# A drain on GpSimd between each four gathers and the next in the edge passes of a graph network

## The chip, the cores and the metric

The kernel runs on one core of a Trainium2 chip. Times are device microseconds of one execution; before the change the median of 3 runs is 4023.77 us.

## What is computed

Two graph layers over 6250 nodes with rows of 256 numbers and 100,000 edges sorted by their target node. Layer 0 is a GAT layer with 4 heads, followed by one head of dot-product attention; layer 1 is a GAT layer with 8 heads and two edge types, followed by a feed-forward block with 1024 hidden units. What the change touches is the sum over edges, which each of the three attentions does once:

```python
alpha = _segment_softmax(logits, dst, n)                            # layer 0, GAT
msg = h[src] * alpha[:, :, None]
x1 = jax.ops.segment_sum(msg, dst, num_segments=n)
...
logits2 = jnp.einsum('ec,ec->e', q[d2], k[s2]) * scale              # layer 0, attention
out = jax.ops.segment_sum(v[s2] * alpha2[:, None], d2, num_segments=n)
...
msg = xs_j * a[:, :, None]                                          # layer 1
out = jax.ops.segment_sum(msg, dst, num_segments=n)
```

`h[src]`, `k[s2]`, `v[s2]` and `xs_j = x_src[src]` take a row of a node table for each edge: these are the gathers.

## The kernel before

The program runs in blocks, with a barrier of all engines after each: constants, `visits_and_nodes_in` (first node block, and lists of edges), the edge pass "gat", `nodes_mid`, the edge pass "attn", `nodes_between`, the edge pass "typed", `nodes_ffn`. Every block ends with a drain on each engine, and the barrier at L83 brings two more.

**An edge pass** (`edge_pass`) goes through the edges in NT = 782 tiles of 128. For a tile, GpSimd issues one indirect DMA (L278) that fetches 128 rows of the node table, chosen by `m.src[:, t]`, into place `t % 44` of a ring `X` of 44 tiles (RING). Four tiles make a quarter, 11 quarters the ring. SyncE (L262 to L272) waits in order for the rows of quarter q (L268), tells the others with "arrived" (L269), and then waits until the quarter nine behind (LAG) is used up, which it tells GpSimd with "freed" (L271). GpSimd waits for "freed" ahead of a quarter once the ring is full.

The consumers work in visits (a tile together with a block of 128 target nodes), 16 visits to a batch, 55 batches. In gat and typed ScalarE copies the tails of the gathered rows (L330, waits for "arrived"), PE expands what the target nodes have to give (L427, L431) and transposes logits, VectorE computes logits, runs a chain of scans over a batch for the maxima (L559 to L610), scales the rows by their weights (L645, tells "scaled") and makes one-hot matrices (L633); PE sums the scaled rows by target with them (L464, "summed"), and VectorE adds the sums to the accumulator (L668). In attn VectorE computes dot products of gathered and expanded rows (L510), ScalarE makes the weighted one-hot matrices (L355, L363), and PE uses the gathered rows straight from the ring (L464).

Outside the passes GpSimd does small arithmetic (L837, L953, L1550, L1781 to L1786) and issues other DMAs: in the first block 14 indirect ones of 128 rows (7 at L956, 7 at L957), in `nodes_between` 49 stores at L1546 and three loads of weights at L1540 to L1542, in `nodes_mid` and `nodes_ffn` none. [...]

Of the kernel before, what the change touches and what calls it, by code (L numbers as in the profile page):

```python
# [33 lines left out]
QUARTER = 4  # L34
# [136 lines left out]
def edge_pass(nc, m, dram, ph):  # L171
# [75 lines left out]
    with ExitStack() as ctx:  # L247
# [12 lines left out]
        @block.sync  # L260
        def _(sp):
            for q in range(NTQ):  # L262
                f = q - LAG
                last = None
                if 0 <= f < NTQ - groups:
                    last = sp.value_load(m.index[64:65, f:f + 1], min_val=1, max_val=PAIR_END)
                sp.wait_ge(S[f"rows{q % groups}"], 16 * (q // groups * QUARTER + min(QUARTER, NT - q * QUARTER)))
                sp.sem_inc(S["arrived"], QUARTER)  # L268
                if last is not None:  # L269
                    sp.wait_ge(S["summed" if ph.dot else "scaled"], last)  # L270
                    sp.sem_inc(S["freed"], 1)  # L271

        @block.gpsimd
        def _(pool):
            for t in range(NT):
                if t >= RING and t % QUARTER == 0:
                    pool.wait_ge(S["freed"], t // QUARTER - groups + 1)
                pool.indirect_dma_start(X[:, t % RING, :], None, ph.table,  # L278
                                        bass.IndirectOffsetOnAxis(ap=m.src[:, t:t + 1], axis=0)).then_inc(S[f"rows{t // QUARTER % groups}"], 16)
# [1757 lines left out]
```

## Time and profile before

| | us |
|---|---|
| median of 3 runs (4022.15 to 4024.85) | 4023.77 |
| span of the profiled execution | 4831.1 |
| PE busy | 3023.5 (63%) |
| VectorE busy | 3082.1 (64%) |
| GpSimd busy | 2703.3 (56%) |
| ScalarE busy | 1461.7 (30%) |
| gathers at L278, three groups of 782 | 770.3, 741.1, 772.9 |

The profiled execution is longer than the timed ones by 807 us; times of single instructions come from it. PE, DVE (VectorE), ACT (ScalarE), POOL (GpSimd) and SP (SyncE) are the engines; a q behind a name is the engine's sequencer, whose instructions (drains, semaphore waits) don't count as busy. Lines are those of the kernel. In the groups of the page a row reads: line, engine, operation, written and read tensors, count, then busy us and mean ns of one, then idle us of the engine before them and what ended that.

### The profile page before, as it was taken

The page shows a single profiled execution, that of the slowest core. Times are in us where ns is not written, and L with a number is a line of the kernel's source. Part 1 is how long each engine was busy: PE and PEld are TensorE (multiplying, and loading weights), DVE is VectorE, ACT ScalarE, POOL GpSimd, SP SyncE. Part 2 cuts the span into 40 slices and gives each one's busy share as a digit, 9 for nine tenths or more (in the row PEclk, how much of TensorE's full clock was granted, in tenths as well). Part 3 has the DMA queues.
Part 4 walks back from the last instruction along what each step waited for, and adds up shares of the span by engine and source line. Part 5 has one row for each costly group of instructions (what it writes and reads, how often), then busy time and mean ns, then how long its engine had stood idle before and what let it go on. Part 6 is the DMA issues. An engine that isn't in the chain of part 4 may idle for free. (4 is left out here: it accounts for less than half of the span.)

```text
span 4831.1 us, 70737 instructions
## 1 busy us (share of the span) xinstructions
PE 3023.5 (63%) x14389; PEld 2152.2 (45%) x14389; DVE 3082.1 (64%) x9652; ACT 1461.7 (30%) x4590; POOL 2703.3 (56%) x2963
## 2 busy tenths in 40 slices
PE   5344455555557567777777778834555565656998
PEld 4233333333345344444445455523333343434998
DVE  6455666666667545555555556846666777778786
ACT  2222222222225434445545455500001011101333
POOL 3556665555550245666555552565666666653787
PEclk9667777777778877888888888967777777777999
DMA  4544444444432433333333343643444444443221
GB/s 135 150 120 132 132 134 130 131 134 130 127 112 89 131 94 107 111 110 109 104 102 110 104 113 96 209 134 106 121 122 125 117 123 124 120 121 86 68 71 53
DMA packets 290341, 561.56 MB, mean 116 GB/s; under 512 B 85318, under 2 KB 183278, under 8 KB 289998
## 3 DMA queue, kind: packets, MB, share of 16 engines
q0 software_dynamic: 115872, 326.30, 24.3%
q10 hardware_dynamic: 101462, 168.49, 11.4%
q1 hardware_dynamic: 72664, 63.00, 4.5%
q8 instruction: 118, 1.93, 0.2%
q14 instruction: 225, 1.84, 0.1%
HBM read 479.67 MB, written 77.89 MB: 115 GB/s over the span
## 5 line engine op out<-in xcount | busy, mean ns | idle before, releaser
L464 PE MATMUL psum<-big,onehots_or_distances 128*128 128x264 f32 (+2 forms) x5280 | 1889.5, 485 | 314.6 <-issue 143.2
L464 PEld LDWEIGHTS psum<-big,onehots_or_distances 128*128 128x128 f32 x5280 | 1065.1, 233 | 554.9 <-issue 266.0
L278 POOL DMA_INDIRECT big<-table_attn,src_by_edge x782 | 741.1, 948 | 751.2 <-SPq L271 343.3
L668 DVE TENSOR_TENSOR acc<-acc,psum 128x264 f32 (+2 forms) x1320 | 559.4, 424 | 872.7 <-remote 404.2
L278 POOL DMA_INDIRECT big<-table_gat,src_by_edge x782 | 770.3, 985 | 528.0 <-SPq L271 289.1
L278 POOL DMA_INDIRECT big<-table_typed,src_by_edge x782 | 772.9, 988 | 483.0 <-SPq L271 242.4
L427 PE MATMUL psum<-big,onehot_t 128*128 x2640 | 510.4, 308 | 245.1 <-issue 132.8
L447 PE MATMUL psum<-growth,ones 64*128 64x4 f32 (+2 forms) x330 | 89.5, 341 | 901.1 <-DVE growth L610 855.6
L510 DVE SCALAR_TENSOR_TENSOR dot_products<-psum,big 128x258 f32<-128x258 f32 x880 | 364.4, 421 | 421.2 <-PE psum L427 240.8
L645 DVE TENSOR_TENSOR big<-big,psum 128x512 f32<-128x512 f32 x880 | 594.3, 675 | 9.6 <-issue 0.5
L447 PEld LDWEIGHTS psum<-growth,ones 64*128 64x128 f32 (+2 forms) x330 | 74.8, 281 | 980.6 <-DVE growth L610 923.5
L427 PEld LDWEIGHTS psum<-big,onehot_t 128*128 128x128 bf16 x2640 | 271.0, 106 | 495.3 <-issue 361.1
L363 ACT ACTIVATE onehots_or_distances<-onehots_or_distances,weight,neg_weight 128x128 f32<-128x128 f32 x880 | 420.9, 478 | 0.0
L339 ACT ACTIVATE psum<-psum,first_hot 128x4 f32<-128x4 f32 (+1 forms) x110 | 26.4, 240 | 1297.9 <-DVE big L645 1023.5
L330 ACT ACTIVATE dot_products<-big 128x8 f32 (+1 forms) x880 | 155.8, 213 | 869.0 <-issue 811.4
L355 ACT ACTIVATE onehots_or_distances<-iota,tables 128x128 f32<-128x128 f32 x880 | 342.2, 389 | 249.0 <-PE psum L427 116.8
L633 DVE TENSOR_TENSOR onehots_or_distances<-iota,tables 128x512 f32<-128x512 f32 x440 | 300.0, 682 | 0.0
L1842 PEld LDWEIGHTS psum<-big 128*128 128x128 f32 x1568 | 183.9, 193 | 7.1 <-ACT big L1795 4.7
L1842 PE MATMUL psum<-big 128*128 128x128 f32 x1568 | 184.7, 276 | 3.6 <-ACT big L1795 3.6
L431 PEld LDWEIGHTS psum<-big 128*128 128x128 bf16 x1184 | 113.2, 102 | 157.8 <-issue 80.5
L1852 PE MATMUL psum<-big 128*128 128x256 f32 x784 | 177.2, 379 | 0.0
L1803 ACT ACTIVATE big<-psum,big 128x128 f32<-128x128 f32 x392 | 106.7, 383 | 228.5 <-PE psum L1842 228.5
(284 smaller groups left out, 4101.0 us busy)
## 6 DMA issues: line engine op xcount, KB each, us to landing
onehot_t<-onehots ACTq DMA_DIRECT2D x73, 512.0 KB
big<-visit_positions ACTq DMA_DIRECT2D x55, 512.0 KB
onehots<-big ACTq DMA_DIRECT2D x37, 512.0 KB
big<-onehots ACTq DMA_DIRECT2D x37, 512.0 KB
big<-in_x_dram SPq DMA_DIRECT2D x98, 128.0 KB, 2.7
big<-table_gat,src_by_edge POOLq DMA_INDIRECT x782
big<-table_attn,src_by_edge POOLq DMA_INDIRECT x782
big<-table_typed,src_by_edge POOLq DMA_INDIRECT x782
```

The costliest lines, as they stand in the source:

```text
L278: pool.indirect_dma_start(X[:, t % RING, :], None, ph.table, bass.IndirectOffsetOnAxis(ap=m.src[:, t:t + 1], axis=0)).then_inc(S[f"rows{t ...
L355: nc.scalar.activation(m.dist[:, v % 4, :], m.iota[:, :], ACT.Abs, scale=-1.0, bias=column(k, 0)[:, g:g + 1]).then_inc(S["distance"], 1)
L363: nc.scalar.activation(m.onehots[:, v % 8, :], m.dist[:, v % 4, :], ACT.Relu, scale=m.neg_weight[:, k % 2, g:g + 1], bias=m.weight[:, k % ...
L427: last = nc.tensor.matmul(ps[:, exp_banks[v % EB], 0:K], spreading, ph.tab[:, bass.ds(blk, 1), s, :].rearrange("p a k -> p (a k)"), start= ...
L447: nc.tensor.matmul(grow_ps, m.ones[0:R, :], m.growth[0:R, 0:H], start=True, stop=True)
L464: last = nc.tensor.matmul(sum_ps(w), onehot_at(v), rows, start=(v % 2 == 0), stop=(v % 2 == 1))
L510: nc.vector.scalar_tensor_tensor(m.junk[:, v % 3, 0:K], ps[:, exp_banks[v % EB], 0:K], 1.0, tile_at(places[v % G // 2], v, K), ALU.mult, A ...
L633: nc.vector.tensor_tensor(m.onehots[:, at:at + 4, :], m.iota[:, :].unsqueeze(1).to_broadcast([P, 4, P]), column(k, 0)[:, g:g + 4].unsqueez ...
L645: nc.vector.tensor_tensor(Y[:, at:at + 2, 0:D].rearrange("p a (h c) -> p a h c", h=H), rows, row_weights[:, g:g + 2, :].unsqueeze(3).to_br ...
L668: nc.vector.tensor_tensor(row, row, sum_ps(w), ALU.add).then_inc(S["added"], 1)
L1842: last = nc.tensor.matmul(ps[:, 2 + 2 * (p % 2) + f // 4, (f % 4) * P:(f % 4 + 1) * P], w1_t[:, c, f * P:(f + 1) * P], uT[:, p % 2, c * P: ...
L1852: last = nc.tensor.matmul(ps[:, 6 + p % 2, 0:D], g[:, p % 2, f, :], w2_t[:, f, :], start=(f == 0), stop=(f == FC - 1))
```

## The change

In `edge_pass` GpSimd executes a drain ahead of every quarter of four gathers but the first, before it waits for "freed". The drain carries no semaphore. That is 195 drains in each of the three passes.

```diff
         @block.gpsimd
         def _(pool):
             for t in range(NT):
+                if t and t % QUARTER == 0:
+                    pool.drain()
                 if t >= RING and t % QUARTER == 0:
                     pool.wait_ge(S["freed"], t // QUARTER - groups + 1)
                 pool.indirect_dma_start(X[:, t % RING, :], None, ph.table,
```

## Rows read from the trace of the kernel before

**Rows 1.** Windows of the three streams: stretch, its us, busy us of each engine.

```profile
145.00:1433.00 1288.00, 623.79 (x2726) 443.00 (x2727) 777.53 (x2197) 308.46 (x698) 770.30 (x782) 0.71 0.45 132
1643.80:2925.30 1281.50, 906.83 (x4439) 587.51 (x4440) 688.49 (x2969) 610.93 (x1821) 741.12 (x782) 0.82 0.38 107
3144.30:4389.80 1245.50, 677.95 (x2726) 451.11 (x2727) 850.53 (x2302) 123.67 (x588) 772.92 (x782) 0.72 0.43 121
```

**Rows 2.** Timeline of GpSimd at gat's start: start us, us, [idle before].

```profile
145.05 1.00 POOL L278 DMA_INDIRECT big<-table_gat,src_by_edge  x1 [10.43 <-POOLq L83]
146.36 0.95 POOL L278 DMA_INDIRECT big<-table_gat,src_by_edge  x1 [0.30 <-issue]
147.61 0.94 POOL L278 DMA_INDIRECT big<-table_gat,src_by_edge  x1 [0.30 <-issue]
148.85 0.95 POOL L278 DMA_INDIRECT big<-table_gat,src_by_edge  x1 [0.31 <-issue]
```

**Rows 3.** Waits of GpSimd in gat, attn and typed: us in total, times, longest.

```profile
POOL big L278 <- SPq L271: 289.1, 52, 7.9
...
POOL big L278 <- SPq L271: 343.3, 141, 26.1
...
POOL big L278 <- SPq L271: 242.4, 53, 7.8
```

**Rows 4.** Waits, whole span: the tail copies for "arrived".

```profile
ACT dot_products L330 <- SPq L268: 54.8, 15, 7.2
```

**Rows 5.** VectorE's groups in gat, attn and typed: the add at L668.

```profile
L668 DVE TENSOR_TENSOR acc<-acc,psum 128x264 f32 x411 | 173.1, 421 | 452.2 <-remote 404.2 <-issue 47.3 <-PE psum L464 0.6
...
L668 DVE TENSOR_TENSOR acc<-acc,psum 128x258 f32 x413 | 173.2, 419 | 82.7 <-PE psum L464 53.7 <-issue 20.2 <-DMA skip_rows<-big 6.9
...
L668 DVE TENSOR_TENSOR acc<-acc,psum 128x272 f32 x411 | 177.1, 431 | 324.1 <-DMA acc<-in_weights_dram,acc 259.6 <-issue 44.1 <-PE psum L464 20.3
```

**Rows 6.** Line L278: ns min/median/max, first and last start us.

```profile
L278 POOL DMA_INDIRECT big<-table_gat,src_by_edge x782: 940/946/1427, 145.1 to 1432.0; - x196
L278 POOL DMA_INDIRECT big<-table_attn,src_by_edge x782: 940/946/1102, 1643.9 to 2924.3; - x196
L278 POOL DMA_INDIRECT big<-table_typed,src_by_edge x782: 940/946/1446, 3144.4 to 4388.8; - x196
```

**Rows 7.** The last block's end: drain by its line, last operation by the timeline.

```profile
L1729 POOLq DRAIN  x1: 837/837/837, 4827.4 to 4827.4; - x1
...
4827.45 0.72 POOL L1786 TENSOR_TENSOR big<-big 128x256 f32<-128x256 f32 x1
```

**Rows 8.** The ends of gat, attn and typed: drains by line; gat's last gather.

```profile
L247 POOLq DRAIN  x1: 10667/10667/10667, 1430.3 to 1430.3; - x1
...
L247 POOLq DRAIN  x1: 11112/11112/11112, 2922.2 to 2922.2; - x1
...
L247 POOLq DRAIN  x1: 10672/10672/10672, 4387.2 to 4387.2; - x1
...
1431.96 0.95 POOL L278 DMA_INDIRECT big<-table_gat,src_by_edge  x1 [0.30 <-issue]
```

**Rows 9.** Line L268 on SyncE, told of rows: first and last start.

```profile
L268 SPq EVENT_SEMAPHORE  x588: 17/17/700, 151.7 to 4392.1; - x196
```

**Rows 10.** The first block's end: drain and DMAs by line, last operation by timeline.

```profile
L880 POOLq DRAIN  x1: 1932/1932/1932, 133.9 to 133.9; - x1
...
L957 POOL DMA_INDIRECT acc<-in_weights_dram,acc x7: 941/945/1008, 42.8 to 86.7; - x7
...
133.95 0.67 POOL L953 TENSOR_TENSOR big<-big,half 128x1 f32<-128x1 f32 x1 [0.42 <-DVE big L1127]
```

**Rows 11.** The end of nodes_between: the same three.

```profile
L1513 POOLq DRAIN  x1: 4303/4303/4303, 3134.3 to 3134.3; - x1
...
L1546 POOL DMA_DIRECT2D x_after_layer<-big x49: 582/584/609, 2984.9 to 3132.0; - x49
...
3133.27 0.56 POOL L837 TENSOR_TENSOR big<-big,half 128x1 f32<-128x1 f32 x1
```

## The prediction

> **What bounds the kernel now.** I read the views in this order: the groups of instructions by line, for what a gather costs; the busy time of each engine over the three gather streams (from a pass's first gather to its last); the waits of GpSimd; the timeline of GpSimd inside a stream; and last the drains that the program already holds at the end of its blocks.
>
> The three edge passes are most of the kernel: their streams cover 1288, 1281.5 and 1245.5 us, 3815 of the 4831.1 us of the profiled span [rows 1]. No engine is full there: PE is busy 624, 907 and 678 us, VectorE 778, 688 and 851 us, GpSimd 770, 741 and 773 us. GpSimd is closer to full than its busy time says. Inside a stream gathers follow each other at 1.25 us from start to start, 0.95 us of work and 0.30 us of dispatch [rows 2], so 782 gathers need 782 x 1.25 = 978 us of each stream whatever the rest does. What it waits for beyond that is "freed", the ring's space, told by SyncE: 289, 343 and 242 us [rows 3]. That is 1.2 to 1.8 us for each of the 195 places between two quarters. The other side hardly ever waits for rows: ScalarE's copies wait 54.8 us in 15 times for the arrival that SyncE tells [rows 4]. So in the profiled execution consumers set the pace, in the chain of one batch (shown by VectorE's add at L668, idle 452, 83 and 324 us before it [rows 5]), and GpSimd has a quarter of the stream to spare.
>
> **The profiled execution is not the timed one.** The span is 4831.1 us, the median 4023.77 us: 807 us are missing in the timed runs, and where they go decides this case. Two ends: taken off everywhere in proportion (x 0.833), the streams sum to 3178 us, 1059 each; taken off the streams alone, to 3008 us, 1003 each. GpSimd's 978 us may well not shrink: a gather takes 946 ns at the median in all three passes, busy or calm neighbours alike [rows 6]. The idle time before L668 sums to 859 us, about the 807 that are missing, and lies in the first and the third pass. Without it these two would be 1288 - 452 = 836 and 1245 - 324 = 921 us long, both under GpSimd's 978. I take it therefore that in the timed runs **gat and typed run at GpSimd's own pace**, and attn at something from 1052 us (3008 - 2 x 978) to 1199 us (1281.5 - 83). This is my choice, and it is not shown by a row.
>
> **The change part by part.** It adds one instruction, a drain ahead of every quarter but the first: t = 4, 8, ... 780, 195 in each pass and 585 in all, none of them moved past another queue. Nothing is removed. Behind it on GpSimd's queue stand the wait for "freed" and the next four gathers; behind these SyncE's wait for the quarter's rows, its "arrived" and, in SyncE's order, the "freed" of the quarter nine behind; behind "arrived" ScalarE's tail copies and PE's expansion of attn.
>
> What does a drain cost behind gathers? [...] After plain GpSimd arithmetic (last block) the drain ends 4827.4 + 0.84 = 4828.25, 0.08 us after the last operation (4827.45 + 0.72) [rows 7]: that is the **base**. After the 782 gathers of a pass the drain ends 1430.3 + 10.67 = 1440.97, and the last gather ended at 1431.96 + 0.95 = 1432.90: **8.07 us** later. The other two passes give the same: 2933.3 against 2925.25 and 4397.9 against 4389.75 [rows 8]. SyncE told of typed's last rows at 4392.1 [rows 9], so 5.8 of these 8 us come after everything had landed. After the first block, 14 indirect DMAs long before it (the last began at 86.7), the drain ends 133.9 + 1.93 = 135.85, 1.2 us after the last operation (133.95 + 0.67) [rows 10]. After the block between the layers, with 52 DMAs issued by GpSimd (49 at L1546 and 3 loads of weights), it ends 3134.3 + 4.30 = 3138.6, 4.7 us after the last operation (3133.27 + 0.56) [rows 11]. Less the base: 1.15 / 14 = 0.082 and 4.65 / 52 = 0.089 us for each DMA. [...] The first gather behind a drain took 1.00 us where the others take 0.95 [rows 2]: 0.05 us. The dispatch of 0.30 us is there today as well. Sum: 0.08 + 0.34 + 0.05 = **0.47 us a drain**, 195 x 0.47 = 92 us a pass. [...]
>
> [...]
>
> What lies on the path: GpSimd's need rises from 978 to 978 + 92 = 1070 us a stream. Gat and typed, at 978, go up by 92 each, 184 us. Attn at 1052 to 1199 goes up by 18 or not at all; the work that hides it there is the chain of distance, one-hot and dot product on ScalarE, VectorE and PE. Profiled, all of it would be hidden in gat and typed too: 0.47 is less than 1.2 to 1.8 us. [...] **Forecast: 4023.8 + 184 = 4208 us.** With the missing 807 us spread in proportion it is 3 x (1070 - 1059) = 33, 4057 us; with attn bound as well 4226 us.
>
> **The rivals.**
> 1. **The drain waits until its gathers have landed.** [...] At the start of gat the fourth gather ended at 148.85 + 0.95 = 149.80 and SyncE told of its rows at 151.7 [rows 2, 9]: 1.9 us, of which SyncE's own waking is a part; I take 1.6 to 1.9. A drain then costs 1.6 + 0.08 + 0.05 = 1.73 to 2.03 us, 337 to 396 us a pass, a need of 1315 to 1374 us, over every estimate of a stream: 3945 to 4122 less 3178 to 3008, so +767 to +1114, **4790 to 5140 us**. [...] Against it: the drain of 1.2 us, 47 us after its last DMA, shows a cost that is no landing.
> 2. **8 us whatever the number of gathers.** 195 x 8.07 = 1574, a need of 2552 us a stream, 7656 less 3178 to 3008: **8500 to 8670 us**. Against it: 1.2 and 4.7 us in the other blocks.
> 3. **The base alone.** 0.08 to 0.13 us, 16 to 25 us a pass, at GpSimd's pace in two passes: +31 to +50, **4055 to 4074 us**. Against it: the drains of the other blocks and of the passes [rows 8, 10, 11]. [...]
> 4. **Not slower: GpSimd is not the bound in the timed runs.** If its cadence shrinks without the profiler as the rest does (1.25 x 0.833 = 1.04 us, 814 us a stream of 1059), each quarter leaves 245 / 195 = 1.26 us, and a drain of 0.47 us is paid out of the wait for "freed": **4024 us**. It decides as soon as the drain costs less than that wait at every quarter. For it: the waits for "freed" and the few waits for rows [rows 3, 4]. Against it: 0.95 us of a gather is work of its own cores, and the same in three passes.
> 5. **Faster**, by gathers less bunched that leave the DMA engines to the other loads: no wait in the rows has a size that such a thing would take away, at most some 20 us, 4004 us.
>
> **How the numbers follow.** 0.47 us a drain at GpSimd's pace: 0.40. Landing: 0.22. Base alone: 0.10. Eight us: 0.07. Not slower, about 4024: 0.17. Faster: 0.04. The likeliest is 4208 us; its own range is 4057 to 4226. The range of 8 in 10 has to take in the not slower case and most of the landing case: 4016 to 5000 us leaves out rival 2, the faster case and the top of rival 1, some 0.18. A measurement of this kernel can tell 0.2%, 8 us, from no change. Slower by more than that are the forecast, the landing, the base and the 8 us, 0.79. Within it lies the not slower case but for a little, 0.16, and 0.05 are left for faster.
>
> **What the profile of the changed kernel would show.** 195 drains a pass at the new line, each ending some 0.4 us after the fourth gather's end (1.7 to 2.0 with rival 1, 8.1 with rival 2, 0.1 with rival 3). The start-to-start distance across a quarter at least 1.7 us where it is 1.25 now. GpSimd's waits for "freed" smaller by about 90 us a pass, and with rival 1 gone, replaced by ScalarE's, PE's and VectorE's waits for "arrived". [...] The profiled span would move less than the median. What would make it wrong: the choice that the timed runs are at GpSimd's pace, and the reading of three drains as a price per entry.

## The result, and the profile after

The changed kernel takes 5565.89 us (median of 4 runs, 5556.34 to 5569.69), the one before 4022.96 in the same comparison: a ratio of 1.3838, with a 95% interval of 1.382 to 1.3855. That is 1543 us more where 184 were forecast, and above the range. The sign was right, the size was not.

The profiled span is 5568.0 us, which this time agrees with the timed runs. Windows of the three streams, kernel after (stretch, its us, busy us of PE, PE's weight loads, VectorE, ScalarE and GpSimd, granted clock, share of the DMA engines, GB/s), to be held against [rows 1]:

```profile
144.80:1756.30 1611.50, 683.41 (x2788) 454.22 (x2788) 792.22 (x2244) 307.63 (x707) 762.70 (x782) 0.67 0.37 105
1954.00:3456.20 1502.20, 983.37 (x4524) 654.63 (x4524) 723.18 (x3025) 625.67 (x1856) 739.74 (x782) 0.81 0.32 92
3658.50:5142.60 1484.10, 697.10 (x2788) 457.29 (x2788) 862.18 (x2351) 117.71 (x597) 755.05 (x782) 0.69 0.37 102
```

The streams cover 4597.8 of 5568.0 us. Nothing but the drains was added to any engine; the same work is spread thinner.

Waits, kernel after, whole span (us in total, times, longest), against [rows 3, 4]:

```profile
ACT dot_products L332 <- SPq L268: 2626.2, 391, 12.5
POOL big L280 <- SPq L271: 1691.9, 548, 5.8
...
PE psum L429 <- SPq L268: 498.5, 175, 12.4
```

ScalarE waited 54.8 us for rows in the profile of before, 1465.5 in a second profile of the same kernel (experiment e9), and now waits 2626.2: the consumers starve, and the gathers set the pace. GpSimd's 1691.9 us look like waiting for "freed", in 548 of 585 places. The timeline shows that they are not. Timeline of GpSimd in gat, kernel after (start us, us, [idle before]), and under it the drain and SyncE's telling of these rows, by line (ns min/median/max, start):

```profile
910.47 0.94 POOL L280 DMA_INDIRECT big<-table_gat,src_by_edge  x1 [2.71 <-SPq L271]
911.72 0.95 POOL L280 DMA_INDIRECT big<-table_gat,src_by_edge  x1 [0.30 <-issue]
912.97 0.95 POOL L280 DMA_INDIRECT big<-table_gat,src_by_edge  x1 [0.30 <-issue]
914.22 0.94 POOL L280 DMA_INDIRECT big<-table_gat,src_by_edge  x1 [0.30 <-issue]
917.89 0.94 POOL L280 DMA_INDIRECT big<-table_gat,src_by_edge  x1 [2.73 <-SPq L271]
...
L277 POOLq DRAIN  x1: 5464/5464/5464, 911.7 to 911.7; - x1
...
L268 SPq EVENT_SEMAPHORE  x1: 17/17/17, 917.0 to 917.0; - x1
```

Read it step by step. GpSimd's sequencer reaches the drain at 911.7, while the quarter's second gather begins, so the drain's 5.46 us lie mostly beside gathers. It ends at 911.7 + 5.46 = 917.16. The fourth gather ended at 914.22 + 0.94 = 915.16: the drain ends **2.0 us after it**, and 0.2 us after SyncE told of the rows (917.0). The next gather starts 0.73 us after that, at 917.89; between gathers of a quarter it is 0.30. SyncE's "freed", to which the row gives the idle time, is told at 917.04, 0.07 us after the rows and 0.12 ahead of the drain's end, so it is merely the last semaphore event that the profile saw; by the program's count (`t // QUARTER - groups + 1`, with LAG 9) the "freed" that GpSimd needs there is one that SyncE tells after the rows of the quarter before. From start to start across the quarter it is 3.67 us, where it was 1.25 [rows 2].

Line L280 and the drains, kernel after, in gat (the DMA's time runs from issue to landing), against [rows 6, 8]:

```profile
L280 POOL DMA_INDIRECT big<-table_gat,src_by_edge x782: 940/946/1666, 144.8 to 1755.3; - x196
...
DMA to landing us min/median/max: 2.7/2.8/6.5
...
L277 POOLq DRAIN  x585: 5121/5544/8521, 146.1 to 5133.9; - x195
...
L247 POOLq DRAIN  x1: 4517/4517/4517, 1754.3 to 1754.3; - x1
```

A gather still takes 946 ns, and lands 2.8 us after its start, 1.85 us after its end. The drain at the end of the pass comes down from 8.07 to 1754.3 + 4.52 - (1755.3 + 0.95) = 2.57 us behind the last gather.

Over all 585 drains, worked out from the starts and ends in the trace: from the last gather's end to the drain's end at least 1.93 us, 2.04 at the median, 2.35 in the mean; from there to the next gather 0.73. Held against the moment at which the last of the quarter's rows had landed (the last update of their semaphore by the DMA engines), the drain ends 0.20 us later, 0.200 to 0.206 in all 585 places, while the landing itself came 1.73 to 4.85 us after the gather's end. The drain's end follows the landing. Instead of the 0.30 us of before, 2.35 + 0.73 lie between the quarters: **2.78 us more, of which 1.84 are an ordinary landing, 0.20 from the landing to the drain's end, 0.31 the landings that come late, and 0.43 the restart**. 585 x 2.78 = 1626 us. The streams grew from 3027.5 us (profile below, experiment e9) to 4597.8, by 1570; 47 of the other 56 us are gathers that take less long (2304.8 us of work before, 2257.5 after). The rest of the kernel went from 991.3 to 970.2 us: the consumers have less left to do when the last gather is over (VectorE reaches its drain at L247 behind attn 40.3 us after that gather in e9, and 26.9 us after it now). GpSimd's shorter drains at the ends of passes have no part in it: in e1 below they still end 8.07 us behind the last gather, and its rest is 971.1 us. Together +1549 between the two spans, against +1543 between the medians.

### The profile page after: what moved, and what is told of

Read it like the earlier page. It is cut to its first block and busy times, and to the rows that moved or that the text cites. A ratio compares the mean times of both kernels' runs of the same rounds, so it can differ in the third digit from the quotient of the medians.

```text
span 5568.0 us, 71322 instructions
## 1 busy us (share of the span) xinstructions
PE 3134.2 (56%) x14389; PEld 2204.6 (40%) x14389; DVE 3096.1 (56%) x9652; ACT 1453.5 (26%) x4590; POOL 2676.3 (48%) x2963
## 3 DMA queue, kind: packets, MB, share of 16 engines
q8 instruction: 118, 1.93, 0.1%
## 5 line engine op out<-in xcount | busy, mean ns | idle before, releaser
L466 PE MATMUL psum<-big,onehots_or_distances 128*128 128x264 f32 (+2 forms) x5280 | 1981.8, 504 | 24.9 <-ACT onehots_or_distances L365 9.5
L280 POOL DMA_INDIRECT big<-table_attn,src_by_edge x782 | 739.7, 946 | 960.2 <-SPq L271 547.6
L280 POOL DMA_INDIRECT big<-table_gat,src_by_edge x782 | 762.7, 975 | 858.8 <-SPq L271 631.1
L466 PEld LDWEIGHTS psum<-big,onehots_or_distances 128*128 128x128 f32 x5280 | 1080.8, 240 | 192.4 <-DVE onehots_or_distances L635 31.0
L280 POOL DMA_INDIRECT big<-table_typed,src_by_edge x782 | 755.1, 966 | 741.7 <-SPq L271 513.2
L444 PE MATMUL psum<-ident,logit 128*64 128x128 f32 (+2 forms) x165 | 64.3, 390 | 1482.8 <-DVE logit L553 811.6
L332 ACT ACTIVATE dot_products<-big 128x8 f32 (+1 forms) x880 | 156.9, 213 | 2677.4 <-SPq L268 2626.2
L429 PE MATMUL psum<-big,onehot_t 128*128 x2640 | 553.8, 330 | 512.3 <-SPq L268 498.5
L444 PEld LDWEIGHTS psum<-ident,logit 128*64 128x64 f32 (+2 forms) x165 | 22.3, 135 | 1536.1 <-DVE logit L553 837.2
L429 PEld LDWEIGHTS psum<-big,onehot_t 128*128 128x128 bf16 x2640 | 295.9, 114 | 777.8 <-issue 661.5
L525 DVE TENSOR_TENSOR raw<-dot_products,psum 128x64 f32<-128x64 f32 x55 | 14.4, 262 | 763.6 <-ACT dot_products L332 763.6
L522 DVE TENSOR_TENSOR dot_products<-dot_products,psum 128x256 f32<-128x256 f32 x55 | 23.2, 421 | 566.4 <-ACT dot_products L332 566.4
L433 PEld LDWEIGHTS psum<-big 128*128 128x128 bf16 x1184 | 139.1, 125 | 233.0 <-issue 167.9
```

Of the source, the lines that this page charges most:

```text
L280: pool.indirect_dma_start(X[:, t % RING, :], None, ph.table, bass.IndirectOffsetOnAxis(ap=m.src[:, t:t + 1], axis=0)).then_inc(S[f"rows{t ...
L332: nc.scalar.activation(tails_at(k)[:, g:g + 2, :], twins_at(places[g // 2], D, D + T), ACT.Copy).then_inc(S["tails"], 1)
L429: last = nc.tensor.matmul(ps[:, exp_banks[v % EB], 0:K], spreading, ph.tab[:, bass.ds(blk, 1), s, :].rearrange("p a k -> p (a k)"), start= ...
L466: last = nc.tensor.matmul(sum_ps(w), onehot_at(v), rows, start=(v % 2 == 0), stop=(v % 2 == 1))
```

## The experiments

What stood open after the result: whether the 2.04 us are a wait for the landing or the drain's own work, and how the two combine; where the restart comes from; whether a price per DMA exists at all; and whether GpSimd really set the pace before.

**e1: wait for the quarter's rows instead of draining.** If the drain only waits for the landing, a semaphore wait for the same landing costs nearly the same.

```diff
             for t in range(NT):
+                if t and t % QUARTER == 0:
+                    r = t // QUARTER - 1
+                    pool.wait_ge(S[f"rows{r % groups}"], 16 * (r // groups + 1) * QUARTER)
                 if t >= RING and t % QUARTER == 0:
```

> In place of the drain GpSimd waits for the semaphore of the quarter it has just issued, until its rows have landed. Landing theory (the drain costs what the landing takes, and a restart of 0.73 us): the wait costs the same landing, 1.84 us after the fourth gather's end, but the next gather starts 0.26 us after it, as behind every other wait. The distance across a quarter falls from 3.73 to 3.05 us, 585 x 0.68 = 398 us less than the changed kernel: 5150 to 5200 us. Theory that the drain's time is its own work and only happens to be as long as the landing: the same here, since the wait has the landing anyway. Theory that the loss is made by the drain alone, and that a landing would be hidden: near the kernel before, under 4200 us.

5187.97 us, ratio 1.2889 (1.2867 to 1.291). Timeline of GpSimd and SyncE's row by line:

```profile
903.98 0.95 POOL L281 DMA_INDIRECT big<-table_gat,src_by_edge  x1 [0.30 <-issue]
907.04 0.95 POOL L281 DMA_INDIRECT big<-table_gat,src_by_edge  x1 [2.10 <-SPq L271]
...
L268 SPq EVENT_SEMAPHORE  x1: 17/17/17, 906.8 to 906.8; - x1
```

The same place without a drain: the rows are told of 1.87 us after the fourth gather's end (904.93), and the next gather starts 0.24 us later. So some 1160 of the 1543 us are what one pays for waiting for the landing, and 378 us, 0.65 a quarter, belong to the drain itself: 0.49 of slower restart (0.73 against 0.24), and 0.16 of the 0.20 us by which the drain ends behind the landing.

**e2: wait for the rows, then drain.** With the landing taken out of it the drain shows its own time.

```diff
+                if t and t % QUARTER == 0:
+                    r = t // QUARTER - 1
+                    pool.wait_ge(S[f"rows{r % groups}"], 16 * (r // groups + 1) * QUARTER)
+                    pool.drain()
```

> The same wait for the rows, and then the drain. Landing theory: the drain finds everything landed and costs 0.1 us, or 0.08 + 4 x 0.085 = 0.42 us if there is a price for each entry, and the restart of 0.73 us: 3.9 to 4.2 us across a quarter where the changed kernel has 3.73, so 5680 to 5860 us. Theory of own work of 2 us: 0.95 + 1.84 + 0.26 + 2.0 + 0.73 = 5.8 us across a quarter, near 6770 us.

5648.96 us, ratio 1.4048 (1.4007 to 1.4088), and in the trace (timeline, then the drains by line):

```profile
904.15 0.95 POOL L282 DMA_INDIRECT big<-table_gat,src_by_edge  x1 [0.30 <-issue]
908.04 0.95 POOL L282 DMA_INDIRECT big<-table_gat,src_by_edge  x1 [2.94 <-issue]
...
L279 POOLq DRAIN  x585: 364/364/382, 152.0 to 5218.8; - x195
```

This is close to the number that the prediction had (0.42): behind landed rows the drain takes **0.364 us**, 0.04 + 4 x 0.082 with the price per gather of e5 below, at the median of 585 and 0.382 at most. It did not take 2 us, so the 2.04 us of the changed kernel are not the drain's own work. And this kernel is only 83 us slower than the changed one, 0.14 a drain. The drain's end lies 0.39 us behind the landing here (0.41 at most in 585 places), and 0.20 us there. (The 0.19 us of difference would be 109 us in all; landings that came 0.05 us earlier in the mean here take some 30 of them back.) The time lay 30 us below the landing theory's range, which took the whole price as added.

**e3 and e10: other work instead of a drain.** Kernel before, with one GpSimd operation of some 0.6 us (0.56 to 0.6) between quarters, and with two. If GpSimd sets the pace in the timed runs, each shows at once; if it has a quarter of the stream to spare, as the profile of before read, neither does.

```diff
+                if t and t % QUARTER == 0:
+                    for i in range(1):
+                        f = t // QUARTER * 2 + i
+                        nc.gpsimd.tensor_tensor(m.filler[:, f:f + 1], m.ones[:, 0:1], m.half[:, :], ALU.pow)
                 pool.indirect_dma_start(X[:, t % RING, :], None, ph.table,
```

(e10: `range(2)`.)

> The kernel before, with one small operation of GpSimd (a power of one column, 0.67 us in the first block) between each four gathers and the next; it has no DMA and nobody waits for it. Theory that in the timed runs GpSimd's own pace of 978 us a stream sets the passes: the streams of before are 4023 - 973 (what is not stream in the changed kernel) = 3050 us, 116 us over 3 x 978, a room of 0.2 us a quarter; 585 x 0.75 - 116 = 323 us more, 4300 to 4380 us. Theory that the consumers set the pace in the timed runs as they do in the profiled one, with 1.2 us or more of room: no change, 4023 us within 10 us.

> The kernel before with two powers of one column between each four gathers and the next. One cost 262 us in all, 0.45 us a quarter. Theory that GpSimd sets the pace from end to end: the second costs its whole 0.56 to 0.6 us and a dispatch of under 0.1 us, 585 x 0.6 to 0.65 = 350 to 380 us more, 4640 to 4670 us. Theory that consumers set it in part: less than 300 us more.

4288.16 us, ratio 1.065 (1.0632 to 1.0668), and 4630.05 us, ratio 1.1521 (1.15 to 1.1541): +262 for the first, +342 for the second. Each is a little below the number expected. Timeline of GpSimd, e3:

```profile
905.13 0.96 POOL L282 DMA_INDIRECT big<-table_gat,src_by_edge  x1 [0.30 <-issue]
906.23 0.56 POOL L281 TENSOR_TENSOR filler<-ones,half 128x1 bf16<-128x1 f32 x1
906.97 1.00 POOL L282 DMA_INDIRECT big<-table_gat,src_by_edge  x1 [0.18 <-issue]
```

Nothing absorbs even the first 0.45 us a quarter. In the timed runs GpSimd has no slack at all.

**e9: the kernel before, profiled once more.** The prediction assumed that the first profiled execution, 807 us longer than the timed ones, had its extra time in the consumers.

> The kernel before once more, for its profile. Theory that the 807 us by which its profiled execution was longer came from the taking of that one profile (the profiled executions of all changed kernels so far last as long as their timed ones): a span of 4010 to 4030 us, streams of 1000 to 1030 us each, GpSimd's distance across a quarter 1.25 us nearly everywhere and waits for freed under 30 us a pass. Theory that a profile always costs this kernel 800 us, since its gathers leave no gap: a span near 4830 us again, with waits for freed of 240 us and more.

4020.65 us. Windows of its three streams, columns as above, and under them ScalarE's wait for rows and what GpSimd waited for in gat:

```profile
146.40:1171.80 1025.40, 670.28 (x2771) 449.43 (x2772) 785.63 (x2228) 309.14 (x705) 778.83 (x782) 0.76 0.58 166
1372.70:2351.90 979.20, 798.13 (x4456) 543.06 (x4456) 702.00 (x2983) 603.05 (x1826) 741.20 (x782) 0.94 0.50 140
2566.50:3589.40 1022.90, 684.07 (x2769) 449.72 (x2769) 859.48 (x2332) 120.14 (x595) 784.81 (x782) 0.78 0.53 148
...
ACT dot_products L330 <- SPq L268: 1465.5, 377, 12.5
...
  issue: 231.2, 759
  SPq L271: 15.2, 22
```

Attn's stream is 979 us, where 782 x 1.25 gives 978; gat and typed lie 45 us above it, most of that in gathers of 1.2 to 1.6 us. GpSimd waits 15.2 us for "freed" in gat, not 289 [rows 3], and ScalarE waits 1465.5 us for rows, not 54.8 [rows 4]. Those two groups told of one unusual execution: this one is as long as the timed runs, and the first was not.

**e4, e6 and e8: other distances between drains.** A drain at every 8th, 44th and every single gather.

```diff
+                if t and t % 8 == 0:
+                    pool.drain()
```

(e6: `t % 44 == 0`; e8: `if t:`.)

> The drain only ahead of every second quarter, 97 in a pass. Landing theory: each drain costs as much as now, 2.84 us in the mean over the streams (4598 - 2934 = 1664 us for 585): 2934 + 291 x 2.84 + 973 = 4730 us, the distance across a drain 3.7 us at the median as now. Theory that a drain's price is set by the number of gathers behind it: eight gathers, up to twice the price, 3.7 + 2.4 = 6.1 us across a drain and up to 5566 us in all; with 0.085 us an entry beside the landing no difference from the first.

> The drain only ahead of each 44th tile, 17 in a pass, 51 in all. Theory that the list of entries is worked off while the last gathers are landing: 44 x 0.083 = 3.7 us, longer than the landing of 2.0 us, so 3.7 us behind the last gather and 5.4 us across the drain, 51 x 4.1 = 211 us more than GpSimd's pace: 4180 to 4240 us. Theory that list and landing add up: 5.6 us behind the last gather, near 4320 us. Theory that it is the landing alone: 2.05 us behind the last gather, near 4130 us.

> The drain ahead of every tile, 781 in a pass. Landing theory: each gather waits out its own landing, 0.95 + 1.95 + 0.73 = 3.63 us from start to start, 3 x 782 x 3.63 + 973 = 9490 us. Theory of a price that goes with the number of gathers behind a drain: a quarter of the change's price each, the same total as the changed kernel, 5566 us.

4899.43 us, ratio 1.2165 (1.2144 to 1.2186); 4256.48 us, ratio 1.0592 (1.0573 to 1.061); 9680.24 us (one run). From the last gather's end to the drain's end it is 1.91 us at the median with one gather since the last drain, 2.04 with four, 2.23 with eight, 3.76 with 44. Drains of e8; e6's in gat behind the 176th gather, with the telling of its rows and the gathers around it; and the same behind the 220th gather, whose rows came late:

```profile
L277 POOLq DRAIN  x2343: 2686/3072/6687, 146.3 to 9248.5; - x196
...
L277 POOLq DRAIN  x1: 12081/12081/12081, 376.1 to 376.1; - x1
...
L268 SPq EVENT_SEMAPHORE  x1: 17/17/17, 386.4 to 386.4; - x1
...
382.95 1.38 POOL L280 DMA_INDIRECT big<-table_gat,src_by_edge  x1 [0.30 <-issue]
388.95 0.94 POOL L280 DMA_INDIRECT big<-table_gat,src_by_edge  x1 [4.63 <-issue]
...
L277 POOLq DRAIN  x1: 15732/15732/15732, 438.5 to 438.5; - x1
...
L268 SPq EVENT_SEMAPHORE  x1: 17/17/17, 452.4 to 452.4; - x1
...
446.77 0.95 POOL L280 DMA_INDIRECT big<-table_gat,src_by_edge  x1 [0.30 <-issue]
454.99 0.95 POOL L280 DMA_INDIRECT big<-table_gat,src_by_edge  x1 [7.27 <-issue]
```

The first e6 drain ends at 376.1 + 12.08 = 388.18, 3.85 us after its gather's end (384.33) and 1.8 us after SyncE told of the rows. The second ends at 438.5 + 15.73 = 454.23, 6.5 us after its gather's end (447.72), and again 1.8 us after the telling. If the drain took the longer of the landing and of 44 x 0.082 + 0.04 = 3.65 us (the price of e5 below) and no more, it would have ended soon after the telling, near 4.9 us.

The trace says the same of every drain. Its end lies 1.83 to 1.85 us behind the landing in all 51 places of e6, whether that landing took 1.79 or 5.06 us; 0.36 to 0.37 us behind it in all 291 of e4; 0.20 to 0.21 in all 585 of the changed kernel; 0.07 to 0.08 in all 2343 of e8. With 44, 8, 4 and 1 gathers since the last drain these four lie within 0.01 us of 0.04 us and **0.041 us for each gather**, half of the 0.082 us that e5 measures behind landed rows, and it is **added to the landing**. The earliest landings of e6 show another bound: in three places the rows land 1.79, 1.80 and 1.80 us after the gather's end, and the drain ends 3.645 us after it in all three, the least of the 51; 44 x 0.082 + 0.04 is 3.65. At the ends of the passes of the kernel before, the landing takes 2.33 to 2.58 us and the drain ends 8.07 to 8.08 us after the gather's end, as 98 x 0.082 + 0.04 gives (for the 98 see e5), where 2.58 + 98 x 0.041 + 0.04 is 6.6. My estimate from these numbers, for a drain that GpSimd reaches before its gathers end: with n gathers counted it ends at the later of two times, 0.04 + 0.041 n us after the landing and 0.04 + 0.082 n us after the last gather's end. What the drain does in this time no run here shows.

All three were slower than expected, by 16 to 190 us. The sums of e6 and e8 had too little for late landings. That of e4 set out from 2934 us of streams where e9 has 3027, and had 2.84 us a drain where the trace has 2.71 in the mean (2.23 at the median) and 0.43: 291 x 3.14 = 914, against +873 measured.

**e5: a curve of one drain's work.** Nine drains a pass, each behind landed rows, with 4 to 172 gathers since the last. The whole price per gather lies in the drain's own time here.

```diff
+                if t in (4, 12, 28, 60, 124, 204, 300, 428, 600):
+                    r = t // QUARTER - 1
+                    pool.wait_ge(S[f"rows{r % groups}"], 16 * (r // groups + 1) * QUARTER)
+                    pool.drain()
```

> Nine drains a pass instead of 195, ahead of tiles 4, 12, 28, 60, 124, 204, 300, 428 and 600, each behind a wait until the rows of the quarter before it have landed, so that nothing of a landing is in the drain's own time. Between them lie 4, 8, 16, 32, 64, 80, 96, 128 and 172 gathers. Theory of a price for each entry of a list, with a limit near 94 to 96: 0.03 + 0.083 n, that is 0.36, 0.69, 1.36, 2.7, 5.3, 6.7, 8.0 and from there on 8.0 us. Theory that a drain behind landed gathers costs 0.36 us whatever their number: 0.36 nine times. In all some 110 us for the drains, 60 us for 27 landings and 20 us for restarts by the first theory: near 4200 us.

4200.15 us (one run). The drains of gat by line, behind 4, 8, 16, 64, 80, 96, 128 and 172 gathers:

```profile
L279 POOLq DRAIN  x1: 382/382/382, 152.9 to 152.9; - x1
L279 POOLq DRAIN  x1: 696/696/696, 165.5 to 165.5; - x1
L279 POOLq DRAIN  x1: 1344/1344/1344, 188.6 to 188.6; - x1
...
L279 POOLq DRAIN  x1: 5264/5264/5264, 321.7 to 321.7; - x1
L279 POOLq DRAIN  x1: 6571/6571/6571, 437.8 to 437.8; - x1
L279 POOLq DRAIN  x1: 7877/7877/7877, 573.5 to 573.5; - x1
L279 POOLq DRAIN  x1: 4284/4284/4284, 752.1 to 752.1; - x1
L279 POOLq DRAIN  x1: 7877/7877/7877, 989.2 to 989.2; - x1
```

A straight line up to 96, of (7.877 - 0.382) / 92 = **0.0815 us a gather**. Then it misses the plateau that I expected: 128 gathers take 4.284 us, what the line gives for 52, and 172 take 7.877, what it gives for 96. 76 are missing in both cases. The same holds of 106 by the line after 182 gathers, at e5's ends of passes (8.71 us behind the last gather), and of the 8.07 us after 782 [rows 8]: the line gives 98, which is 782 less nine times 76. From which number on they are missing, and why, no run here shows.

**e7: an operation behind the drain.** Is the restart the gather's own preparation, which another operation would cover?

```diff
+                if t and t % QUARTER == 0:
+                    pool.drain()
+                    f = t // QUARTER
+                    nc.gpsimd.tensor_tensor(m.filler[:, f:f + 1], m.ones[:, 0:1], m.half[:, :], ALU.pow)
```

> The changed kernel with the power of one column behind each drain, ahead of the next gather. Alone in the kernel before it cost 0.48 us a quarter. Theory that the 0.73 us from a drain's end to the next gather are the gather's own preparation, which the queue does ahead of time in a stream and can do beside another operation: the power runs in them and adds 0.2 us or less a quarter, 5566 + 585 x 0.2 = at most 5690 us. Theory that the engine is held up as a whole after a drain: 0.6 us more a quarter, 5850 to 5930 us.

5660.67 us, ratio 1.4087 (1.4046 to 1.4127), 95 us above the changed kernel, 0.16 a quarter, for an operation of 0.56. Timeline:

```profile
901.82 0.56 POOL L279 TENSOR_TENSOR filler<-ones,half 128x1 bf16<-128x1 f32 x1 [3.85 <-issue]
902.55 0.99 POOL L282 DMA_INDIRECT big<-table_gat,src_by_edge  x1 [0.18 <-issue]
```

By the trace's starts and ends the drain ends 0.10 us before the operation starts. The operation fits into the 0.73 us: its end at 902.38 is 0.66 after the drain's, and the gather starts 0.17 later. An arithmetic operation thus starts 0.10 us behind a drain, in all 585 places, and a gather 0.73, or 0.18 at the median behind an operation that has run since the drain. That the gather has something to prepare ahead of its recorded start, some 0.55 us of it beside the operation, is my estimate from 0.73 and 0.18; no run here shows such a preparation itself.

## Why the prediction was wrong, point by point

- **Gat and typed run at GpSimd's own pace in the timed runs.** Right, though I called it a choice that no row shows: e3, e10 and e9 show it. The windows of [rows 1] and the waits of [rows 3, 4] say the opposite, and the distance from the profiled span to the median was the reason to doubt them. Attn, which I put at 1052 to 1199 us, was wrong: it runs at 979, at GpSimd's pace as well, so that the 92 us of its drains were left out of the forecast without cause. Why the first profiled execution was 807 us longer stays open.
- **"0.47 us a drain".** This is the step that failed, at the choice of a value between 0.08 us [rows 7] and 8.07 [rows 8]: the sum has no term for the landing, and 2.78 us a quarter were measured. Its 0.34 us, 4 x 0.085, no run shows as such: behind landed rows the whole drain takes 0.364 us (e2), with 0.0815 us a gather (e5) where [rows 10, 11] gave 0.082 and 0.089 us a DMA, and 0.04 us beside them where the base is 0.08. (The 0.089 counts from the last operation's end at 3133.83; the drain of [rows 11] is recorded from 3134.3, and its own 4.303 us give 0.082 as well.) And that is not what one pays. The drain also waits until its DMAs have landed (1.84 us ordinarily, 0.31 more for late ones), and ends 0.20 us behind that. What I weighed against the landing, 1.2 us of drain long after the last DMA [rows 10], shows that there is another cost, not that there is no wait. None of the drains that I read could show the wait: the 4.3 us behind 52 DMAs and the 8.07 behind 782 gathers are what the line of e5 gives for 52 and for 98 landed ones, and behind 14 the landing was long past. A cost that can hide the landing was read as the only one.
- **Rival 1 was the mechanism, and too low too.** Its 1.73 to 2.03 us have 0.05 for the next gather in them; the 1.68 to 1.98 that are left up to the drain's end hold the least drain (1.93) and miss the median by 0.06. Its highest sum, 5140 us, lacks the late landings, 585 x 0.31 = 181, and the restart, 585 x 0.43 = 252: with them it is 5573 us, against 5566 measured. That they meet so closely is in part chance: the 0.05 us (29 us in all) stand beside the 0.43, and the streams of before enter with 3008 us where e9 has 3027. And its 0.08 us behind the landing is 0.20 in the trace, and SyncE's waking, of which I took up to 0.3 us off, is 0.02: from landing to telling 16 or 17 ns in all 588 places of the changed kernel.
- **"The dispatch of 0.30 us is there today as well."** Wrong: 0.73 replaces it. The trace of before had a hint, a first gather of 1.00 us behind a barrier [rows 2], from which I took 0.05; the gathers behind a drain take the usual 0.94 or 0.95 us, and the cost lies before their start.
- **Rivals 2 and 3.** Both fell in e2 (0.364 to 0.382 us in 585 places, neither 8 us nor 0.08). In the changed kernel's trace, too, GpSimd is idle from 915.16, and its drain ends at 917.16, 2.0 us later and not 0.08.
- **Rival 4, not slower.** It fell with e3: 0.45 us a quarter at +262 us.
- **The signs I named.** The drains end 2.04 us after the fourth gather at the median, not 0.4, and those at the ends of the passes came down from 8.07 us to 2.57 in gat, where the landing takes 2.47. The waits for "freed" did not shrink in name, as the profile books the drain's time on them. The profiled span moved by 737 us, less than the median, but since the first one was too long.

## What to carry to other kernels

A GpSimd drain behind indirect DMAs was a wait for memory here: 1.84 us for the landing at the median, 0.04 us more for each gather since the last drain, 0.43 to get going again, and as GpSimd sets the pace all of it is paid each time (1543 us for 585). If the rows' arrival has to be known, wait for their semaphore (0.24 us to restart in e1, not 0.73), and only where they are used. When a profiled execution is a fifth longer than the timed ones, take durations of single instructions from it, and neither waits nor what bounds the kernel; and when a cost is taken from a large case, ask which smaller one it may have covered.

## What the runs showed of the hardware

- GpSimd's drain, reached before its gathers end, ends 0.07, 0.20, 0.36 and 1.83 us after their landing with 1, 4, 8 and 44 of them since the last drain (e8, the changed kernel, e4, e6), however late the landing is. Behind landed gathers it takes 0.364 us with 4 and 7.877 with 96 (e2, e5), 0.0815 us a gather; 128 take 4.284 us and 172 take 7.877. After the 782 of a pass it ends 8.07 us behind the last gather, with landings of 2.33 to 2.58 us.
- A gather of 128 rows starts 0.30 us behind another [rows 2], 0.24 behind the telling of the rows that GpSimd waits for (e1), 0.73 behind a drain (changed kernel); an arithmetic operation 0.10 behind a drain (e7).
- Landings spread: 2.8 us from issue at the median and up to 6.5 in gat (changed kernel). A wait for each quarter's last landing costs the mean: 2.35 us from the last gather's end to the drain's, where the median is 2.04.
- TensorE's granted clock, a stretch's mean as a share of full speed, is 0.76, 0.94 and 0.78 in the three streams before (e9), where PE is busy 65, 82 and 67% of them, and 0.67, 0.81 and 0.69 after, with 42, 65 and 47%. In attn PE's busy time rose from 798.13 to 983.37 us. Nothing here puts that on the path: the sum above closes without it.
